# Selective scan inside a fused two-layer kernel: dt summed in the projection's PSUM bank

### What does this kernel compute?

```python
L = Hh * Ww                                   # 16384 positions, DIN = 128 channels, DSTATE = 16, K = 4
x1 = xm.reshape(Bb, DIN, L)
x2 = xm.transpose(0, 1, 3, 2).reshape(Bb, DIN, L)
xs = jnp.stack([x1, x2], 1)
xs = jnp.concatenate([xs, jnp.flip(xs, -1)], 1)
xdbl = jnp.einsum('bkdl,kcd->bkcl', xs, x_proj_w)
dts, Bs, Cs = jnp.split(xdbl, [DTRANK, DTRANK + DSTATE], axis=2)
dts = jnp.einsum('bkrl,kdr->bkdl', dts, dt_w)
dt = jax.nn.softplus(dts + dt_b[None, :, :, None])
A = -jnp.exp(A_logs)
...
def step(hst, inp):
    u, d, Bc, Cc = inp
    hst = hst * jnp.exp(d[..., None] * A) + (d * u)[..., None] * Bc[:, :, None, :]
    return (hst, jnp.einsum('bkdn,bkn->bkd', hst, Cc))
```

### What does the change do?

The logarithm is written by ScalarE to the PSUM bank `pf` instead of SBUF. VectorE adds relu to it in place there and makes dt*u from the bank, right behind it (p = 5, before p = 6). ScalarE then copies dt from the bank to SBUF (`keep_dt`, p = 6), where the decays read it. The bank is in use longer, so both halves of the next-but-one chunk's `front_bc` come at p = 7, behind a wait for the copy, instead of one at p = 6 and one at p = 7 behind a wait for relu and abs.

```diff
--- before.py
+++ after.py
@@ -893,7 +893,7 @@
             ptr = ctx.enter_context(nc.psum_tensor(fresh("f_ptr"), [P, N], F32))
             pcv = ctx.enter_context(nc.psum_tensor(fresh("f_pcv"), [P, N], F32))
         names = ("bc_steps", "parts_steps", "dtp_ready", "soft_steps",
-                 "relu_ready", "dt_ready", "dtu_ready", "b_ready", "crow_ready", "da_ready", "dbu_ready",
+                 "relu_ready", "dt_ready", "dt_kept", "dtu_ready", "b_ready", "crow_ready", "da_ready", "dbu_ready",
                  "scan_done", "hc_ready", "sum_done", "y_ready", "passed", "skip_ready",
                  "crow_stored", "y_stored0", "y_stored1", "yprev_loaded0", "yprev_loaded1") \
             + tuple(f"c_loaded{p}" for p in range(PAIRS)) \
@@ -1043,7 +1043,7 @@
                 def front_bc(x, part):
 
                     if part == 0:
-                        apart(pe, "relu_ready", 2 * x.g)
+                        apart(pe, "dt_kept", x.g)
                     last = pe.matmul(pf[0:BCW, half(part)], keep["wbc"][:, x.k * BCW:(x.k + 1) * BCW],
                                      columns(view(xm, x), x, part), start=(part == 0), stop=False,
                                      skip_group_check=True)
@@ -1146,8 +1146,9 @@
                             leave_rest(coming, p + 1)
                         if coming.there and 2 <= p <= 3:
                             front_dt(coming, p - 2)
-                        if later.there and p >= 6:
-                            front_bc(later, p - 6)
+                        if later.there and p == 7:
+                            front_bc(later, 0)
+                            front_bc(later, 1)
                         if fills:
                             fill(x, p)
 
@@ -1208,12 +1209,17 @@
 
                 def soft_c(x):
                     wait(act, "soft_steps", 2 * x.g + 1)
-                    act.activation(soft[:, :], soft[:, :], ACT.Ln, bias=1.0).then_inc(s["soft_steps"], 1)
+                    act.activation(pf[:, :], soft[:, :], ACT.Ln, bias=1.0).then_inc(s["soft_steps"], 1)
+
+                def keep_dt(x):
+
+                    wait(act, "dtu_ready", x.g + 1)
+                    act.activation(dt[:, x.slot, :], pf[:, :], ACT.Copy).then_inc(s["dt_kept"], 1)
 
                 def decays(x, p):
 
                     if p == 0:
-                        wait(act, "dt_ready", x.g + 1)
+                        wait(act, "dt_kept", x.g + 1)
                     wait(act, "scan_done", 2 * (PAIRS * x.g + p) - 2)
                     for n in range(2 * p, 2 * p + 2):
                         act.activation(da[:, n % 4, :], dt[:, x.slot, :], ACT.Exp,
@@ -1277,6 +1283,8 @@
                             if p == 4:
                                 soft_b(coming)
                                 soft_c(coming)
+                            if p == 6:
+                                keep_dt(coming)
                         if fills:
                             fill(x, p)
 
@@ -1286,6 +1294,7 @@
                 soft_a(one)
                 soft_b(one)
                 soft_c(one)
+                keep_dt(one)
                 decays(one, 0)
                 chunks(act, body)
                 if fills:
@@ -1298,11 +1307,11 @@
             def _(dve):
                 def finish_dt(x):
                     wait(dve, "soft_steps", 2 * x.g + 2)
-                    dve.tensor_tensor(dt[:, x.slot, :], relu[:, :], soft[:, :], ALU.add).then_inc(s["dt_ready"], 1)
+                    dve.tensor_tensor(pf[:, :], pf[:, :], relu[:, :], ALU.add).then_inc(s["dt_ready"], 1)
 
                 def dt_u(x):
                     apart(dve, "dt_ready", x.g + 1)
-                    dve.tensor_tensor(as_view(dtu[:, x.slot, :], x), as_view(dt[:, x.slot, :], x), view(xm, x),
+                    dve.tensor_tensor(as_view(dtu[:, x.slot, :], x), as_view(pf[:, :], x), view(xm, x),
                                       ALU.mult).then_inc(s["dtu_ready"], 1)
 
                 def scan(x, n):
@@ -1353,7 +1362,6 @@
                             add_y(before)
                         if coming.there and p == 5:
                             finish_dt(coming)
-                        if coming.there and p == 6:
                             dt_u(coming)
                         if fills and p == 3:
                             if x.ahead(-2).there:
```

### Where does the old version spend its time?

One profiled execution on the slowest core, in us unless ns is written; L12 is line 12 of the kernel. 1 busy time (PEld: TensorE's weight loads), 2 busy tenths in 40 slices (PEclk: granted clock), 3 DMA queues, 4 the chain that ended last, 5 costly groups with the idle time before them and its releaser, 6 DMA issues. The chain is left out here.

```text
span 38805.8 us, 602997 instructions
## 1 busy us (share of the span) xinstructions
PE 27030.3 (70%) x136872; PEld 18080.6 (47%) x136872; DVE 34078.0 (88%) x32704; ACT 26073.4 (67%) x62722; POOL 29853.2 (77%) x17748
## 2 busy tenths in 40 slices
PE   4477776677767777677766777677776777766666
PEld 3345553455535455355543555445553445534443
DVE  2289996999969999699996999879996999969999
ACT  0068885688838888388874888658885688845554
POOL 6659994799929999299983999659994799936665
PEclk7688888898878988789888898888988898888777
DMA  3346664566645666356554566546664566634444
GB/s 108 90 153 193 196 198 130 181 195 196 198 120 190 196 197 199 118 191 196 197 185 130 192 196 197 165 148 193 197 198 133 179 195 197 198 116 154 160 161 155
DMA packets 3067279, 6684.20 MB, mean 172 GB/s; under 512 B 645626, under 2 KB 1424348, under 8 KB 3058532
## 3 DMA queue, kind: packets, MB, share of 16 engines
q1 hardware_dynamic: 2624228, 5467.96, 42.8%
q0 software_dynamic: 442368, 1208.55, 10.9%
HBM read 6049.07 MB, written 625.80 MB: 172 GB/s over the span
## 5 line engine op out<-in xcount | busy, mean ns | idle before, releaser
L1391 POOL TENSOR_TENSOR f_hc<-f_hs,f_hc 128x1024 f32<-128x1024 f32 x8192 | 19688.8, 2403 | 1886.4 <-DVE f_hs L1317 1771.5
L1317 DVE TENSOR_TENSOR_SCAN f_hs<-f_da,f_hs,f_pb 128x512 f32<-128x512 f32 x15872 | 19750.4, 1268 | 0.0
L1219 ACT ACTIVATE f_da<-f_dt,aneg 128x512 f32<-128x512 f32 x16384 | 10923.5, 714 | 5069.6 <-DVE f_hs L1317 5034.0
L1078 PE MATMUL f_pb<-f_parts,sel 96*128 96x512 bf16 x16384 | 6724.9, 426 | 8108.3 <-DVE f_hs L1317 7969.4
L1334 DVE TENSOR_TENSOR f_pb<-f_pb,f_dtu 128x1024 f32<-128x1024 f32 x8192 | 9912.0, 1210 | 432.4 <-PE f_pb L1078 431.7
L1379 POOL DMA_INDIRECT f_g<-table,f_now x8064 | 8463.9, 1050 | 2280.4 <-issue 1177.5
L1089 PE MATMUL f_py<-ident,f_hc 128*128 128x128 f32 x65536 | 9914.2, 302 | 237.3 <-DVE f_ybuf L1324 206.0
L1089 PEld LDWEIGHTS f_py<-ident,f_hc 128*128 128x128 f32 x65536 | 8840.7, 157 | 1314.9 <-issue 647.3
L1238 ACT ACTIVATE f_g<-f_g,f_wrow 128x64 f32<-128x64 f32 x32256 | 8383.4, 334 | 0.0
L1078 PEld LDWEIGHTS f_pb<-f_parts,sel 96*128 96x128 bf16 x16384 | 1617.8, 101 | 12123.2 <-DVE f_hs L1317 11715.6
L1115 PE MATMUL f_pcv<-f_smp,f_wc 128*64 128x128 f32 x16128 | 3062.7, 341 | 30.9 <-ACT f_smp L1246 30.4
(11 more groups left out here) (152 smaller groups left out, 20676.4 us busy)
## 6 DMA issues: line engine op xcount, KB each, us to landing
f_hc<-crows SPq DMA_DIRECT2D x8192, 512.0 KB, 4.0
ysum<-f_ybuf SPq DMA_DIRECT2D x1024, 256.0 KB, 4.0
f_ybuf<-ysum SPq DMA_DIRECT2D x768, 256.0 KB, 4.2
f_g<-table,f_now POOLq DMA_INDIRECT x8064
table<-a_rows SPq DMA_DIRECT2D x32, 2112.0 KB, 15.5
gatebuf<-e_gate SPq DMA_DIRECT2D x256, 256.0 KB, 2.1
g_sm<-ysum SPq DMA_DIRECT2D x256, 256.0 KB, 2.8
g_gate<-gatebuf SPq DMA_DIRECT2D x256, 256.0 KB, 4.2
```

What stands on the lines that cost most here:

```text
L1078: last = pe.matmul(pb[:, 2 * (p % 2) + j, :], sel[:, n:n + 1].to_broadcast([96, P]), parts[:, x.slot, :], start=True, stop=True)
L1219: act.activation(da[:, n % 4, :], dt[:, x.slot, :], ACT.Exp, scale=keep["aneg"][:, x.k * DST + n:x.k * DST + n + 1])\
L1317: dve.tensor_tensor_scan(turn(hs[:, n, :], x), turn(da[:, at, :], x), turn(pb[:, at, :], x), 0.0 if begins else hs[:, n, last_col:last_col ...
L1391: pool.tensor_tensor(hc[:, p, :], hs[:, 2 * p:2 * p + 2, :].rearrange("p a b -> p (a b)"), hc[:, p, :], ALU.mult).then_inc(s["hc_ready"], 1)
```

### How long did it take before?

| | |
|---|---|
| median of three runs | 38809.18 us (38808.26 to 38811.77) |
| the profiled execution | 38807.59 us, span 38805.8 us |
| VectorE (DVE) | 34078.0 us busy, 88% of the span |
| GpSimd (POOL) | 29853.2 us, 77% |
| TensorE (PE) | 27030.3 us, 70% |
| ScalarE (ACT) | 26073.4 us, 67% |
| VectorE's wait ahead of `mul_b` (L1334) for TensorE's B rows | 431.7 us in 630 waits |
| granted TensorE clock, mean | 0.849 |

### What was expected?

VectorE was taken to bound the scans; 38809 us less 316 saved on dt and dt*u plus 205 given back by the exposed wait made about 38700 us, range 38500 to 38900.

### What happened to the run time?

The kernel needs nearly the same time, 0.41% less.

The changed kernel takes 38653.12 us (38650.02 to 38657.36, six runs) against 38812.1 us: a ratio of 0.9959, 95% interval 0.9946 to 0.9972, or 159 us faster. Its profiled span is 38648.7 us, at a mean granted clock of 0.847.

What follows compares the result with a forecast made beforehand.

Steps and rivals of the forecast that it cites:

- two terms of the sum: On VectorE: 316 us saved by faster dt and dt*u, and 205 us given back by dt*u's exposed wait behind dt.
- If both come down to 667 ns: VectorE's dt (780 ns) and dt*u (863 ns) both fall to 667 ns: 309 ns per chunk, 316 us in all.
- The spread that the forecast read as interference: VectorE's dt*u, 653 to 1123 ns: the excess was laid to busy GpSimd, which a PSUM operand avoids.
- 0.1 to 0.3 us per chunk exposed, 0.2 at the middle: On VectorE, dt*u right behind dt: its wait, lost overlap and register operation cost 205 us in all.
- its rival: dt and dt*u keep their times; exposed wait or late exponentials cost 307 us: about 39116 us; slower by over 0.2%: 0.20.
- ScalarE's copy off the path: ScalarE's copy, sized at 0.7 us, falls into 1.37 us in which ScalarE waits for the scan.
- TensorE's later projection ahead of its reader: On TensorE, the projection that comes later should still stay ahead of its reader; no cost was given.

### Why was the prediction right in the time and wrong in the main cause?

The time was forecast at 38700 us, within 38500 to 38900, and came out at 38653 us, faster as forecast. The largest gain was not in the forecast at all, though its wait stood in the profile before (431.7 us), and two terms of the sum were mis-sized. That the time fell into the range is luck: the errors cancelled.

**The main cause: VectorE hardly waits any more for the rows of B that TensorE spreads.** That wait, ahead of VectorE's product of B with dt*u, was 431.7 us before and 70.1 us after. It was a matter of TensorE's clock. TensorE waits 1.91 us for a scan, and in the stretch that was looked at, the work behind that wait runs at a granted clock of 0.55 to 0.60. Before, this work was that of the current chunk's first pair, which stands ahead of the B rows that VectorE needs for its product of pair 2 (three convolution matmuls in 1.54 us). With both halves of the projection moved to the last pair, the slow stretch falls on the projection, and the same three matmuls take 0.87 us at a clock of 1.00. Over the seven images the clock is lowered for 51% of the time at that place before and for 1% after. Two runs show it from two sides. The move of the projection alone, in the kernel before, took 38585 us for 38815 and brought the wait to 151.1 us. The kernel before with ten spare matmuls a chunk put into TensorE's wait, and nothing else changed, took 38510 us and brought it to 34.8 us. How the changed kernel got from 151.1 to 70.1 us is not separated: with dt*u alone moved right behind dt, in the kernel before, it also came down, to 215.3 us, in chunks about 2 us longer.

**"If both come down to 667 ns": right for dt, wrong for dt*u.** The sum of dt came from 780 to 670 ns, forecast 667. It had been held up by GpSimd: with two SBUF operands, 224 of its 1024 instructions started during a product of GpSimd and ended 0.56 us after it, the longest after 2105 ns, while in the bank none is over 702 ns. dt*u went from 863 to 880 ns instead of to 667, a miss of 213 ns a chunk, 218 us. Its mean was no interference in the place where it stood: in the two turns (scan directions) that read the input in transposed order it took 1.06 us before and 1.07 us after, in the other two 0.67 and 0.69 us. The spread that the forecast read as interference (653 to 1123 ns, 880 in the middle) was two kinds of operand view under one mean.

**"0.1 to 0.3 us per chunk exposed, 0.2 at the middle", for dt*u standing right behind dt: under-sized.** The trace after has 0.23 to 0.34 us of idle time ahead of dt*u in the mean of a turn, and the overlap of about 0.1 us with the instruction ahead is lost as well. In the last image, from the start of dt to that of dt*u it is 0.97 us, where dt alone occupied 0.58 us before: about 0.38 us more, some 390 us in 1024 chunks, and not 205. Putting one scan between the two in the changed kernel gave back 402 us (38251 us for 38653).

**The terms alone would have given slower.** dt's 113 us less, dt*u's 17 us more and the 390 us of exposed wait make about 39110 us, close to the 39116 us that the forecast gave for its rival, which had the two operations keep their times. The wait that ended (362 us less) made up for it; some 90 us of the gain are left, of which the overlaps lost at the waits that ended are an estimated 40 us (about 500 waits of 0.08 us) and the rest is not assigned. The two mis-sized terms erred one way, the missed item the other.

**What the PSUM operand is worth depends on where dt*u stands.** In the kernel before with dt*u directly behind dt, both still in SBUF, dt*u took 3021 ns in the mean and the kernel 41073 us. In the chunk that was read, it overlaps GpSimd's product and ends 0.90 us after it. The changed kernel, with one operand in PSUM at the same place, has 880 ns there. So the reading from PSUM is what makes this place possible, while the place itself costs about 0.4 us a chunk. The prediction had the bank spare dt*u about 0.2 us of interference that it did not have where it stood, and did not price what the new place would cost from SBUF.

**ScalarE's copy off the path: right. TensorE's later projection ahead of its reader: right for seven images.** ScalarE is busy 433 us more, and no wait of VectorE for a decay appeared. In the last image, where ScalarE and TensorE have no convolution to do, the projection's two matmuls run at a clock of 0.50 where it was looked at, and VectorE waits for B rows there 89 times, 24.5 us in all, which it never did before. The exposed wait (0.38 us a chunk) and these waits (0.19 us) are most of the 0.7 us a chunk that this image loses. The later projection is not enough for them: moved alone, in the kernel before, it left that image at 29.55 us a chunk, without such a wait. That dt*u no longer gives TensorE time between the last scans is the likely other half, and is not tested. GpSimd, whose products now never take over 2402 ns (3135 before), is busy 864 us less, off the path.

### What carries over to other kernels?

Ask of a wait for TensorE which clock the stretch ahead of it had, and what TensorE waited for ahead of that; independent work put in or moved to that place can be worth more than the instructions that a change saves (305 and 230 us here). A dependent instruction belongs at least one independent instruction behind its source: here that alone was 402 us. Before a group's mean is read as interference, split it by the view of its operands and by stage. Count two SBUF operands on VectorE as a risk wherever GpSimd is busy: dt took 780, 861 or 892 ns by its phase against GpSimd, and 670 or 663 ns in the bank.

### What was not expected of the hardware?

The same instruction of VectorE, with the same operands and 512 elements a partition, differs by a factor of 4 by place alone: in the two turns that read the input in row order, dt*u took 0.67 us in the mean in the kernel before and 2.73 us right behind dt, where it overlaps GpSimd's product. And 8820 spare matmuls made a kernel 305 us faster.
